# Future and causal attentions: turns grouped behind the scores, mixes grouped ahead of the next scores

## The edit

In the future and the causal attention all four turns of a batch stand behind the next batch's scores, and all four mixes at the end of the iteration. Between them stand the output product, the values, the taps and the projection. The copy of a finished mix moves to the start of the next iteration, and the causal normalisation of it (spread, logarithm, exponential, product) with it. The causal output of two batches stands at even iterations from 4, so its last one runs in the iteration behind the last scores. The turn of the future part of the mix stands ahead of turns 2 and 3. The offset attention keeps its order.

```diff
+    mixes_last = not offset
...
+            def turn_future(n):
+                pe.wait_ge(*mix_copied.after(At(n - 1)))
+                pe.wait_ge(*fmixed.after(At(n)))
+                for j in range(C):
+                    nc.tensor.matmul(psum[:, 7, j * T:(j + 1) * T], fmix[:, n % 2, j * P:(j + 1) * P], ident[0:T, 0:T],
+                                     start=j == 0, stop=False, is_transpose=True, skip_group_check=True)
...
+                if mixes_last:
+                    if before:
+                        if future:
+                            turn_future(n - 1)
+                        turn(n - 1, 2)
+                        turn(n - 1, 3)
+                    if future and n < NB and n >= 3 and n % 2:
+                        output_of_two(n - 3)
+                    if causal and n == NB:
+                        for i in range(NG):
+                            mix(n - 1, i)
+                    if causal and n >= 4 and n % 2 == 0:
+                        output_of_two(n - 4)
+                    ahead = n + 1 if future else n
+                    if ahead < NB:
+                        if before:
+                            pe.wait_ge(*copied.after(At(n - 1), 2))
...
+                        values(ahead)
+                    if future and ahead < NB:
+                        for x in range(2):
+                            for half in range(2):
+                                pe.wait_ge(*shifted.after(At(n), 2 * x + half))
+                                future_taps(ahead, x, half, 2 * x + half)
+                    for x in pieces(n):
+                        if n < NB:
+                            if before:
+                                pe.wait_ge(*copied.after(At(n - 1), 3))
+                            project(*x, 5)
...
+                    if n >= NB:
+                        output_of_last(n - 2)
+                    if before and not (causal and n == NB):
+                        for i in range(NG):
+                            mix(n - 1, i)
+                    continue
                 if before:
                     turn(n - 1, 2)
                     mix(n - 1, 0)
                     turn(n - 1, 3)
                     mix(n - 1, 1)
                     mix(n - 1, 2)
...
+                if mixes_last and last and not (causal and n > NB):
+                    copy_mix(n - 2)
                 if before:
                     copy_turned(n - 1, 0)
...
-                    if before:
-                        spread_denominators(n - 1)
+                    if last:
+                        spread_denominators(n - 2)
...
+                if causal and n >= 4 and n % 2 == 0:
+                    add_two(n - 4)
```

More of the change, by code:

```diff
@@ L1652, in mix @@
                     pe.wait_ge(*mix_copied.after(At(n - 1)))
[L1653 to L1657, removed]
                 pe.wait_ge(*copied.after(At(n), i))
@@ L1684, in output_of_two @@
             def output_of_two(n):
-                wait_norm_read(n + 1, n + 3)
+                wait_norm_read(n + 1, n + (4 if causal else 3))
                 pe.wait_ge(*added.after(At(n // 2 - 1)))
@@ L1696, in output_of_last @@
                 pe.wait_ge(*(mix_copied if future else normed).after(At(n)))
+                if mixes_last and n == NB - 2:
+                    pe.wait_ge(*copied.after(At(NB - 1), 2))
                 for m in range(C):
@@ L1763, in _ @@
                 if beside.halves(n):
-                    pe.wait_ge(*added.after(At(n - 3 if offset else (n - 4) // 2)))
+                    pe.wait_ge(*added.after(At(n - 3 if offset else (n - 5) // 2 if causal else (n - 4) // 2)))
                     beside.pe(pe, n, 6)
+                if mixes_last:
[15 more added lines that the diff above has]
+                            pe.wait_ge(*copied.after(At(n - 1), 2))
+                        elif future:
+                            pe.wait_ge(*v_read.after(At(n)))
+                            pe.wait_ge(*qm_read.after(At(n)))
+                        values(ahead)
[9 more added lines that the diff above has]
+                            project(*x, 5)
+                    if future and n in (NB - 1, NB):
+                        for m in range(2):
+                            up_ahead(2 * (n - (NB - 1)) + m)
+                    if causal and n >= NB:
+                        for k in range(2):
+                            pe.wait_ge(*masked.after(At(NB - 1), 2 * (n - NB) + k))
+                            weights.turn(pe, 2 * (n - NB) + k)
+                    if n >= NB:
[4 more added lines that the diff above has]
+                    continue
@@ L1771, in _ @@
                     mix(n - 1, 2)
-                ahead = n + 1 if future else n
+                ahead = n
                 if ahead < NB:
@@ L1775, in _ @@
                         pe.wait_ge(*copied.after(At(n - 1), 2))
-                    elif future:
-                        pe.wait_ge(*v_read.after(At(n)))
-                        pe.wait_ge(*qm_read.after(At(n)))
                     values(ahead)
@@ L1781, in _ @@
                     mix(n - 1, 3)
[L1782 to L1786, removed]
                 for x in pieces(n):
@@ L1789, in _ @@
                         project(*x, 5)
-                if offset and n in CROSS_AT:
+                if n in CROSS_AT:
                     project_cross(*CROSS_AT[n], 5)
[L1792 to L1799, removed]
+                if last and now:
                     output(n - 2)
@@ L1802, in _ @@
                     output_of_last(n - 2)
-                elif not offset and n >= 3 and n % 2:
-                    output_of_two(n - 3)
         @block.scalar
@@ L1914, in _ @@
                     copy_turned(n - 1, 3)
-                if n == NB:
+                if n == NB and causal:
+                    beside.act_invert(act, n, 6)
+                    take_logs(n - 2)
+                    invert(n - 2)
+                if n == NB and not future:
                     copy_mix(n - 1)
@@ L1918, in _ @@
                         weights.take(act, 0)
-                    if not future:
-                        take_logs(n - 1)
-                        invert(n - 1)
+                    take_logs(n - 1)
+                    invert(n - 1)
                 if now and offset:
@@ L1926, in _ @@
                     exps(n, 1)
-                else:
+                elif not (causal and n == NB):
                     beside.act_invert(act, n, 6)
@@ L1940, in _ @@
                     nc.scalar.activation(fprob[:, n % 2], fscore[:, n % 2], ACT.Exp).then_inc(fexped.sem, 1)
-                if before and n < NB:
+                if before and n < NB and not mixes_last:
                     copy_mix(n - 1)
@@ L1955, in _ @@
                     take_cross_keys(CROSS_AT[n][1], 5)
-                if not future and before and n < NB:
+                if offset and before and n < NB:
                     take_logs(n - 1)
                     invert(n - 1)
+                if causal and last and now:
+                    take_logs(n - 2)
+                    invert(n - 2)
                 if not offset:
@@ L2192, in _ @@
                         take_cross_queries(CROSS_AT[n][1], 5)
-                if not offset and n < (NB - 1 if future else NB) and n >= 3 and n % 2:
+                if future and n < NB - 1 and n >= 3 and n % 2:
                     add_two(n - 3)
+                if causal and n >= 4 and n % 2 == 0:
+                    add_two(n - 4)
                 beside.dve_scale(dve, n)
@@ L2271, in _ @@
                     beside.pool_sum(pool, n)
-                if n >= 2 and not future:
+                if n >= 2 and offset:
                     normalise(n - 2)
@@ L2279, in _ @@
                         move(n, r)
+                if n >= 2 and causal:
+                    normalise(n - 2)
                 if n < NB and offset:
```

## The program it belongs to

```python
# the first block: causal attention with four future columns for each token
attn = einsum('bhtd,bhsd->bhts', q, k) * hs ** -0.5
k_future = einsum('btfc,dc->btfd', up_future, W_k)      # four future keys
future_attention = einsum('bhtd,bhtfd->bhtf', q, k_future)
sm = softmax(attn up to the diagonal, future_attention)
v_future = einsum('btfc,dc->btfd', up_future, W_v)      # four future values
x = x + (sm_causal @ v + sum_f(sm_future * v_future)) @ W_proj.T
# the fifth block: causal attention of the tokens to the first 112 context rows
scores = where(causal, -inf, einsum('blhd,bshd->bhls', q, k))
x = x + einsum('bhls,bshd->blhd', softmax(scores * scale), v) @ Wo + bo
```

## The kernel as it stood

| what | us |
|---|---|
| median of three runs | 1618.31 |
| the profiled execution | 1622.2 |
| its span | 1620.4 |
| TensorE busy, of the span | 1499.6 |
| VectorE busy | 911.8 |
| ScalarE busy | 801.0 |
| GpSimd busy | 455.4 |
| first to last scores of the future attention (16 batches) | 78.9 to 305.8 |
| first to last scores of the causal attention (16 batches) | 1398.7 to 1534.3 |
| TensorE busy in 90 to 310 us (220 us of the future attention) | 210.34 |
| TensorE busy in 1410 to 1540 us (130 us of the causal attention) | 123.77 |

### One profiled run, no edit

One profiled execution on the slowest core, in us unless ns is written; L12 is line 12 of the kernel. 1 busy time (PEld: TensorE's weight loads), 2 busy tenths in 40 slices (PEclk: granted clock), 3 DMA queues, 4 the chain that ended last, 5 costly groups with the idle time before them and its releaser, 6 DMA issues. The chain is left out here.

```text
span 1620.4 us, 34430 instructions
## 1 busy us (share of the span) xinstructions
PE 1499.6 (93%) x13418; PEld 979.7 (60%) x13418; DVE 911.8 (56%) x1920; ACT 801.0 (49%) x1583; POOL 455.4 (28%) x416
## 2 busy tenths in 40 slices
PE   8899999799999999999899999998997999799975
PEld 3345554445456666666547999997454666466642
DVE  4487778711476676775332121111565888667758
ACT  5356555433345555556412222222365787457766
POOL 0123332412100000001077000000722777456632
PEclk9999999989999999999799999999998999999989
DMA  7000000020010000000163999995479442000001
GB/s 273 1 1 1 1 1 1 1 81 1 19 53 21 21 22 21 21 12 3 61 227 104 333 324 328 325 324 201 120 200 243 94 104 61 13 13 13 2 1 46
DMA packets 147539, 149.62 MB, mean 92 GB/s; under 512 B 69890, under 2 KB 134594, under 8 KB 147378
## 3 DMA queue, kind: packets, MB, share of 16 engines
q1 hardware_dynamic: 144306, 140.08, 28.0%
q0 software_dynamic: 3072, 7.34, 1.5%
HBM read 119.87 MB, written 27.53 MB: 91 GB/s over the span
## 5 line engine op out<-in xcount | busy, mean ns | idle before, releaser
L1043 DVE CUSTOM_DVE_ANT_0 fold_part<-psum,masked 112x439 f32<-112x439 f32 x256 | 143.0, 611 | 58.5 <-PE psum L882 58.5
L2707 DVE TENSOR_TENSOR masked<-masked 128x512 f32<-128x512 f32 x70 | 49.7, 711 | 201.0 <-ACT masked L2609 201.0
L980 ACT ACTIVATE f_hidden<-psum,key_mask 125x448 f32<-125x448 f32 x192 | 107.9, 638 | 52.7 <-PE psum L902 52.7
L2550 PEld LDWEIGHTS psum<-mix_xb,mix_up 128*128 128x128 f32 x1120 | 130.6, 192 | 2.1 <-issue 0.4
L2550 PE MATMUL psum<-mix_xb,mix_up 128*128 128x128 f32 x1120 | 130.7, 275 | 0.0
L2560 PE MATMUL psum<-mix_down,masked 128*128 128x256 f32 x560 | 127.0, 380 | 0.1
L2220 POOL TENSOR_TENSOR fold_part<-fold_part,a_rden 112x896 f32<-112x896 f32 x32 | 53.8, 1699 | 227.5 <-DVE a_rden L2079 227.5
L1614 PE MATMUL psum<-fold_full,hT 128*112 128x512 f32 x256 | 113.8, 598 | 3.0 <-DVE fold_part L2031 3.0
L2560 PEld LDWEIGHTS psum<-mix_down,masked 128*128 128x128 f32 x560 | 103.5, 190 | 13.3 <-DVE masked L2707 0.4
L1646 PE MATMUL psum<-ident,second_result 112*112 112x112 f32 x512 | 73.8, 278 | 18.7 <-ACT masked L1876 9.9
L1876 ACT COPY masked<-psum 112x448 f32<-112x448 f32 x128 | 65.3, 531 | 50.8 <-PE psum L1646 50.5
(11 more groups left out here) (357 smaller groups left out, 3206.9 us busy)
## 6 DMA issues: line engine op xcount, KB each, us to landing
mix_up<-in_moe_up SPq DMA_DIRECT2D x35, 1024.0 KB, 5.0
mix_down<-in_moe_down SPq DMA_DIRECT2D x35, 1024.0 KB, 7.4
offset_rows<-join_rows SPq DMA_DIRECT2D x16, 784.0 KB, 5.9
hrow<-offset_rows SPq DMA_DIRECT2D x16, 784.0 KB, 5.3
x_ctx<-in_ctxT SPq DMA_DIRECT2D x16, 375.0 KB, 3.2
slots_x<-masked SPq DMA_DIRECT2D x1, 4480.0 KB, 21.0
mix_rows<-slots_x SPq DMA_DIRECT2D x35, 128.0 KB, 2.5
slots_y<-mix_result SPq DMA_DIRECT2D x35, 128.0 KB, 2.7
```

What stands on the lines that cost most here:

```text
L980: nc.scalar.activation(probs[0:rows, 4 * (c % 2) + r], psum[0:rows, bank("tile", n, 4 * c + r), 0:G].rearrange("p (k t) -> p k t", k=4), A ...
L1043: nc.vector.tensor_tensor_reduce(unused[:, at], psum[0:T, at, 0:KEYS], masked[0:T, n * KEYS:(n + 1) * KEYS], -1.0, -3.0 * NEG, ALU.add, AL ...
L2550: mm = nc.tensor.matmul(psum[:, 2 * u + half, m * BLOCK:(m + 1) * BLOCK], e_up[:, w, c, (half * H4 + m) * P:(half * H4 + m + 1) * P], xb[: ...
```

## On the chip

Run time went up by 1.1%.

The changed kernel takes 1636.91 us (median of 4 runs, 1631.86 to 1642.74) against 1617.65 us (4 runs, 1614.71 to 1619.59): a ratio of 1.0107, 95% interval 1.0072 to 1.0141, so it is slower, by about 17 us. Its profiled execution took 1637.58 us, its span is 1635.8 us.

What follows compares the result with a forecast made beforehand. It took a loop across engines to bound the future attention (0) and TensorE the causal one (4.5 us saved), with half a us from the tail: 1618.3 - 5 = 1613 us, 8 times in 10 between 1606 and 1619.5 us.

Steps and rivals of the forecast that it cites:

- The future attention is a loop through VectorE, ScalarE and GpSimd, and TensorE's order costs nothing there, 0 give or take 2 us: Future attention: mixes ahead of the scores cost nothing, shorter TensorE work brings nothing; 0, give or take 2 us.
- The rival with late taps: Future attention: output ahead of taps delays them; half a us in ten batches, with longer causal tail about 1623; slower 0.12.
- Mixed weight widths cost a drain, and grouping saves 0.3 us in each causal batch, 4.5 us: Causal attention: one 0.2 us drain fewer per batch, plus 0.1 to 0.2 us; 0.3 us in 15 batches, 4.5 us.
- The causal attention is bound by TensorE: Causal attention: TensorE runs almost without a gap, 9.04 us for a batch.
- The last output moves behind the last turns, where TensorE partly waits anyway, so the tail is even: Causal tail: last output of two batches, about 3 us, moves behind the last turns; even, minus half a us.

## Afterwards

### Why the prediction was wrong

The forecast was 1613 us, and the kernel took 1636.91 us, above the range and on the other side. The main cause of the loss is the layer norm that runs beside both attentions, products of TensorE in a fixed place with VectorE, GpSimd and ScalarE behind it. The new order put TensorE's work in front of what it must wait for: in the future attention the output of two batches waits for the norm's centring (13.3 us of idle TensorE in three iterations), and in the causal attention the norm's own products wait for GpSimd's sums (11.4 us, 2.2 us before). With the future output alone put back behind the taps, the loss fell from 1.07% to 0.49%; with the norm's causal products moved behind the turns as well, to 0.24% (interval -0.01% to 0.48%; it overlaps that of the step before). With ScalarE's copy of the mix moved as well, 0.20% under the old kernel was left (interval 0.05% to 0.35%).

- *The future attention is a loop through VectorE, ScalarE and GpSimd, and TensorE's order costs nothing there, 0 give or take 2 us.* This step failed. The loop is as described, though its period of 15.44 us was read from two rows and reaches 17.45 us where the norm runs beside it: with the output put back and turns and mixes grouped, the last of GpSimd's scalings comes at 316.23 us, at 316.46 us in the old kernel. But the step summed TensorE's durations and left out the semaphores at the head of the moved output. It shares a PSUM bank with the norm's mean, and waits until VectorE has read it, behind all four shifts of the same iteration; taps that need only the shifts queue behind it. Two periods grew from about 17 to 22.7 us: TensorE stood still for 4.4 to 4.5 us, and the output behind the wait took 1.6 us longer than elsewhere, at a granted clock of 0.50. The future attention alone cost 0.38%. The rival with late taps was named, but as half a us in ten batches, and it is 5 to 6 us in two.
- *Mixed weight widths cost a drain, and grouping saves 0.3 us in each causal batch, 4.5 us.* The mechanism held, and the size was about right. The values fell from 1.05 to 0.95 us and the projection from 1.70 to 1.60 us from start to start, and a batch without an output, from turn 2 to the next scores, from 4.94 to 4.62 us. At clocks of 0.97 to 0.99, TensorE is busy 7.3 us less in the new causal loop than in the old; some 3 us of it is work at the edges of the two stretches compared, which leaves some 4 us. The Trainium skill, page "TensorEngine Tiling (Array Packing)", section Key Properties, says that changing the tiling mode drains TensorE; these rows agree, at 0.1 to 0.2 us a change (the projection takes 1.50 us ahead of a full-width product, 1.60 ahead of mixes, 1.70 ahead of scores).
- *The causal attention is bound by TensorE.* This step failed too: the new causal order alone cost 0.65%. It is true of the old order, with 7.0 us idle in a loop of 127.9 us. It did not stay true: the new loop, with the future output put back, has 22.7 us idle in 136.3 us. GpSimd's sums for the norm and ScalarE's copies are not there when TensorE asks for them. The change itself put work ahead of both: on GpSimd the product of the causal normalisation ahead of the sums (one sum whose input was there at 1462.02 us started at 1464.71 us behind it), on ScalarE the copy of the mix ahead of the copies of turns. The first is read from the trace and was not tried alone. Outputs at even batches may add to it, as they leave the odd iterations short; that was not isolated either. The step took a busy engine for a bound that would follow its work down.
- *The last output moves behind the last turns, where TensorE partly waits anyway, so the tail is even.* It missed by about 3 us: the stretch behind the loop took 86.0 us at a clock of 0.86, in the old order 82.8 us at 0.85. The old order made this output, of some 3.1 us, right behind the loop (2.6 us behind GpSimd's last start on the scores), with the last turns and mixes still to come. The new one makes it behind those (at 11.0 us), where TensorE waits only 0.2 us, and stands still for 2.9 us ahead of it for GpSimd's sum.

Each step counted durations. The Trainium skill, page "Trainium Architecture — The Big Picture", section Inside one NeuronCore, says that each engine has its own instruction stream and that they synchronise only through semaphores; the trace agrees, with taps ready at about 178.1 us that start at 186.34 us behind a waiting output.

What stays open: the rest of the causal loss is not split to the end. The last step, moving the copy of the mix, took 0.44% off the ratio, but the traced loop got only 1.8 us shorter. GpSimd's sums ahead of the product of the normalisation, and causal outputs at odd batches in the grouped order, were not tried.

### What to carry to other kernels

When work moves forward in an in-order engine, list the waits at its head, of bank and buffer reuse too, and find for each the place of its releaser in the releaser's own program; durations alone say nothing of that. Look in the other engines' programs too for what the move puts in front of old work there. Secondary work beside a loop, here a layer norm with products in six iterations of the future loop and eight of the causal one, deserves its own look, since a window taken from any other iteration doesn't show it. And when a bound engine is relieved, ask which latency was hidden behind its work: here GpSimd's sums and ScalarE's copies became waits.

### What the runs showed of the hardware

The same program scattered more than the change was to bring: the kernel before took 1613.56 to 1632.30 us in 31 runs, at a granted clock of 0.972 in the fastest and 0.964 in the slowest. Its causal loop took 136.10 us at 0.94 in one trace and, with the same code, 127.90 us at 0.99 in another. In the future attention of the changed kernel TensorE stood still for 4.46 us, until 180.86 us. In the next 3.15 us the granted clock was 0.50, so TensorE ran at 1.2 and not at 2.4 GHz, and from 186.34 us on it was 1.00 again. The eight matmuls of the output were busy 3.36, 3.35 and 3.36 us behind the three waits of 4.4 to 4.5 us, and 1.69 us in each of the four iterations without one.

In the changed kernel, a stretch of the causal loop shows an idle TensorE ahead of slow matmuls (timeline):

```profile
1530.59 0.98 PE L1647 MATMUL psum<-ident,second_result 112*112 112x112 f32 x8
1534.22 1.71 PE L1647 MATMUL psum<-ident,second_result 112*112 112x112 f32 x8 [2.66 <-ACT masked L1908]
1535.73 5.47 PE L1693 MATMUL psum<-qz_all,weights 128*128 128x224 f32 x16
1541.04 1.03 PE L1609 MATMUL psum<-weights,gateT 128*112 128x256 f32 x4
```

The output took 5.31 us from start to start where the same output at 1477.85 us took 3.10 us; in 1527 to 1547 us the granted clock was 0.83, so TensorE ran part of this stretch at 1.2 and not at 2.4 GHz. A wait of 2.7 us thus went with some 2.2 us more behind it. That waits of this kind explain the lower clock of the stretch behind the loop, 0.81 against 0.87 in the kernel before, wasn't shown: of the three mended kernels two had 0.81 there too, and one 0.86.
